# Auxiliary steps of a fused conv-attention kernel on other slots, with their PSUM work divided anew between three engines

### Which function is being tuned?

```python
q, k, v = wq @ xf, wk @ xf, wv @ xf                      # 32 channels, per image
x = x + wo @ (softmax(k^T q, axis=2) @ v^T)^T            # first layer ("conv")
t = tokens(x)                                            # [4, 1024, 64]
h = ln(t); Q, K, V = h @ Wq, h @ Wk, h @ Wv              # 8 heads of 64
t = t + concat(softmax(causal(Q K^T / 8)) @ V) @ Wo      # second layer
wx = batchnorm(ln(t) @ W^T) * gamma + beta               # third layer
y_i = sigmoid(wx_i + y_(i-1) @ V^T);  t = t + y          # 1024 steps, solved here by sweeps
```

### What does the change do?

The slots of the auxiliary steps move. Counted modulo the 18 slots of a unit, queries, outputs and transposed maxima stood at 4, 6, 8, 10, 12, 14, 16 and now stand at 2, 5, 9, 12, 14, 15, 17, so that four of seven come in odd slots, between one pair of scores and the next sums. For queries of the third unit on, ScalarE also copies the bank to SBUF in 32 bits, which frees it, and GpSimd subtracts there; the same is done for sums. The outputs are multiplied with the reciprocals by ScalarE in four activations of 64 columns each, where VectorE did it in one operation; VectorE still computes the reciprocals. A path for split sums that no slot used is dropped, and with it two GpSimd operations for each image in the layer norm. Slots for the keys, the layer norms and the third layer move by a few.

```diff
-CONV_MAXT_SLOTS, CONV_VALUES_SLOT, CONV_VALUES_SLOT_0 = (-4, 4), -2, 2
-QUERY_SLOTS, QUERY_SLOTS_1 = (-32, -28), (-27, -25)
-ATTN_MAXT_SLOT, OUTPUT_SLOTS, LAST_OUTPUT_SLOTS = -4, (12, 16, 24, 28), (12, 14, 24, 25)
+CONV_MAXT_SLOTS = (-4, 4)
+CONV_VALUES_SLOT = -2
+CONV_VALUES_SLOT_0 = 2
+QUERY_SLOTS = (-34, -31)
+QUERY_SLOTS_1 = (-27, -25)
+ATTN_MAXT_SLOT = -4
+OUTPUT_SLOTS = (15, 17, 27, 30)
+LAST_OUTPUT_SLOTS = (14, 17, 23, 24)
 FIRST_SLOT = -12
 
 
 
 LN1_GROUPS = ((0, 1), (1, 2), (2, B))
-LN1_SLOT, LN1_PACE = (22, 66, 96), (0, 1, 2)
-LN1_START_SLOT = (22, 75, 129)
-LN1_APPLY_SLOT = (23, 80, 144, 216)
-KEY_SLOTS = ((32, 34), (89, 93), (157, 161), (227, 231))
+LN1_SLOT = (22, 62, 96)
+LN1_PACE = (0, 1, 2)
+LN1_START_SLOT = (22, 74, 127)
+LN1_APPLY_SLOT = (23, 83, 144, 214)
+KEY_SLOTS = ((32, 35), (89, 93), (157, 161), (227, 229))
 MATRIX_SLOTS = (8, 10, 24, 26)
-LN3_SLOT = (153, 225, 297)
-LN3_PAIR_SLOT = 243
-LN3_THIRD_SLOT = 315
-LN3_TRANSPOSE_SLOTS, WX_SLOTS = (257, 263), (261, 267)
-
-LAST_STATS_SLOT = 349
+LN3_SLOT = (158, 230, 300)
+LN3_PAIR_SLOT = 244
+LN3_THIRD_SLOT = 316
+LN3_TRANSPOSE_SLOTS = (257, 263)
+WX_SLOTS = (265, 269)
+
+LAST_STATS_SLOT = 353
...
+                if late_queries(v):
+                    nc.tensor.wait_ge(s_queries_low, late_queries(v))
...
-                        nc.tensor.wait_ge(s_sums, 2 * (v - B - 1) + c + 1)
+                        nc.tensor.wait_ge(s_sums_out, 2 * (v - B - 1) + c + 1)
...
-                if whole(i):
-                    products = ((xh[b % 2][:, j, 0, :], e32, E_RING),)
-                else:
-                    x_hi, x_lo = xh_hi[b % 2][:, j, :], xh_lo[b % 2][:, j, :]
-                    products = ((x_hi, p_hi, P_RING), (x_lo, p_hi, P_RING), (x_hi, p_lo, P_RING))
-                for n, (x, p, ring) in enumerate(products):
-                    for r in range(2):
-                        last[r] = nc.tensor.matmul(sums_bank(c)[rows(r), cols], x, p[:, (i + r) % ring, src],
-                                                   start=opens and n == 0, stop=n == len(products) - 1,
-                                                   skip_group_check=True)
+                for r in range(2):
+                    last[r] = nc.tensor.matmul(sums_bank(c)[rows(r), cols], xh[b % 2][:, j, 0, :],
+                                               e32[:, (i + r) % E_RING, src], start=opens, stop=True,
+                                               skip_group_check=True)
...
-                nc.tensor.wait_ge(s_sums, n + 1)
+                nc.tensor.wait_ge(s_sums_low, n + 1)
...
+            if what == "outputs":
+                act_outputs(m)
...
             elif what == "queries":
-                nc.scalar.activation(q_hi[k // 2 % Q_RING][:, k % 2 * CW:(k % 2 + 1) * CW], bank[:],
-                                     ACT.Copy).then_inc(s_aux_cast, 1)
+                v, c = k // 2, k % 2
+                ins = nc.scalar.activation(q_hi[v % Q_RING][:, c * CW:(c + 1) * CW], bank[:], ACT.Copy)
+                if not late_queries(v):
+                    ins.then_inc(s_aux_cast, 1)
+                    return
+                if late_queries(v) > NC:
+                    nc.scalar.wait_ge(s_queries_low, late_queries(v) - 2 * NC + c + 1)
+                nc.scalar.wait_ge(s_aux_used, m)
+                nc.scalar.activation(q32[c][:], bank[:], ACT.Copy).then_inc(s_aux_used, 1)
...
-            nc.scalar.activation(o_hi[n % 2][:], sums_bank(c)[:], ACT.Copy).then_inc(s_sums_cast, 1)
+            nc.scalar.activation(o_hi[n % 2][:], sums_bank(c)[:], ACT.Copy)
+            nc.scalar.activation(o32[n % 2][:], sums_bank(c)[:], ACT.Copy).then_inc(s_sums_out, 1)
+
+        def act_outputs(m):
+
+            half = B * NC + AUXES[m][3]
+            i = half % S_RING
+            nc.scalar.wait_ge(s_added, half - S_RING + 1)
+            nc.scalar.wait_ge(s_recip, half + 1)
+            for t in range(TPC):
+                ins = nc.scalar.activation(scaled[:, i, t, :], aux_bank(m)[:, t * PO:t * PO + C], ACT.Identity,
+                                           scale=rden[:, i, t:t + 1])
+            ins.then_inc(s_aux_used, 1)
...
-            if what in SPLIT_AUXES:
+            if split_by_dve(m):
...
+            elif what == "queries" and not late_queries(k // 2):
                 v, cols = k // 2, slice(k % 2 * CW, (k % 2 + 1) * CW)
                 nc.vector.tensor_tensor(out=q_lo[v % Q_RING][:, cols], in0=bank[:], in1=q_hi[v % Q_RING][:, cols],
                                         op=ALU.subtract).then_inc(s_aux_used, 1)
...
-        def dve_scale(half, bank):
+        def dve_reciprocal(half, bank):
+            po = bank[:, 0:TPC * PO].rearrange("p (t c) -> p t c", c=PO)
+            nc.vector.reciprocal(rden[:, half % S_RING, :],
+                                 po[:, :, C:PO].rearrange("p t c -> p (t c)")).then_inc(s_recip, 1)
+            return po[:, :, 0:C]
+
+        def dve_conv_scale(half):
             i = half % S_RING
-            po = bank[:, 0:TPC * PO].rearrange("p (t c) -> p t c", c=PO)
-            nc.vector.reciprocal(rden[:, i, :], po[:, :, C:PO].rearrange("p t c -> p (t c)")).then_inc(s_recip, 1)
+            nc.vector.wait_ge(s_values, closed_by(half // NC, half % NC) + 1)
+            po = dve_reciprocal(half, OT[0])
             if half >= S_RING:
                 nc.vector.wait_ge(s_added, half - S_RING + 1)
             nc.vector.wait_ge(s_recip, half + 1)
-            return nc.vector.tensor_tensor(out=scaled[:, i, :, :], in0=po[:, :, 0:C],
-                                           in1=rden[:, i, :].unsqueeze(2).to_broadcast([P, TPC, C]), op=ALU.mult)
-
-        def dve_conv_scale(half):
-            nc.vector.wait_ge(s_values, closed_by(half // NC, half % NC) + 1)
-            dve_scale(half, OT[0]).then_inc(s_scaled, 1)
+            nc.vector.tensor_tensor(out=scaled[:, i, :, :], in0=po,
+                                    in1=rden[:, i, :].unsqueeze(2).to_broadcast([P, TPC, C]),
+                                    op=ALU.mult).then_inc(s_scaled, 1)
 
         def dve_outputs(m):
+            half = B * NC + AUXES[m][3]
             nc.vector.wait_ge(s_aux, m + 1)
-            dve_scale(B * NC + AUXES[m][3], aux_bank(m)).then_inc(s_aux_used, 1)
-
-        def dve_sums(n):
-
-            nc.vector.wait_ge(s_sums_cast, n + 1)
-            nc.vector.tensor_tensor(out=o_lo[n % 2][:], in0=sums_bank(n % NC)[:], in1=o_hi[n % 2][:],
-                                    op=ALU.subtract).then_inc(s_sums, 1)
+            if half - S_RING >= B * NC:
+                nc.vector.wait_ge(s_aux_used, AUX_OF["outputs", half - S_RING - B * NC] + 1)
+            dve_reciprocal(half, aux_bank(m))
 
...
-                for n in SUMS_AT.get(g, ()):
-                    dve_sums(n)
...
+        def pool_queries(m):
+            v, c = AUXES[m][3] // 2, AUXES[m][3] % 2
+            cols = slice(c * CW, (c + 1) * CW)
+            nc.gpsimd.wait_ge(s_aux_used, m + 1)
+            nc.gpsimd.tensor_tensor(out=q_lo[v % Q_RING][:, cols], in0=q32[c][:], in1=q_hi[v % Q_RING][:, cols],
+                                    op=ALU.subtract).then_inc(s_queries_low, 1)
+
+        def pool_sums(n):
+            nc.gpsimd.wait_ge(s_sums_out, n + 1)
+            nc.gpsimd.tensor_tensor(out=o_lo[n % 2][:], in0=o32[n % 2][:], in1=o_hi[n % 2][:],
+                                    op=ALU.subtract).then_inc(s_sums_low, 1)
...
-            pool_link(nc.gpsimd.tensor_copy(again, x))
-            pool_link(nc.gpsimd.tensor_copy(xh_hi[b % 2][:], x))
-            nc.gpsimd.tensor_tensor(out=xh_lo[b % 2][:], in0=x, in1=xh_hi[b % 2][:],
-                                    op=ALU.subtract).then_inc(s_xt, 1)
+            nc.gpsimd.tensor_copy(again, x).then_inc(s_xt, 1)
...
+                for n in SUMS_AT.get(g, ()):
+                    pool_sums(n)
...
+                for m in auxes_at(g):
+                    if AUXES[m][2] == "queries" and late_queries(AUXES[m][3] // 2):
+                        pool_queries(m)
...
+def late_queries(v):
+
+    n = [x for x in range(B, UNITS) if first_slot(x) + QUERY_SLOTS[0] >= RING_BEFORE]
+    return NC * (n.index(v) + 1) if v in n else 0
+
+
+def split_by_dve(m):
+    _, _, what, k = AUXES[m]
+    return what in SPLIT_AUXES and not (what == "queries" and late_queries(k // 2))
+
+
+AUX_CASTS_BY = [sum(split_by_dve(x) for x in range(m + 1)) for m in range(len(AUXES))]
...
```

More of the change, by code:

```diff
@@ L30 @@
 CONV_WHOLE = 4
-SPLIT_PAIRS = ()
 LN_EPS = 1e-5
@@ L126, in whole @@
 def whole(i):
-    n = i - first_slot(unit_of(i))
-    return n % CONV_WHOLE == CONV_WHOLE - 1 if unit_of(i) < B else n // 2 not in SPLIT_PAIRS
+    return unit_of(i) >= B or (i - first_slot(unit_of(i))) % CONV_WHOLE == CONV_WHOLE - 1
 def diagonals(i):
@@ L271, in build @@
         v_lo = [sb(f"values_low{i}", [P, NT, C], f16) for i in range(2)]
+        q32 = [sb(f"queries{i}", [P, CW]) for i in range(NC)]
+        o32 = [sb(f"sums{i}", [P, CW]) for i in range(2)]
```

(22 more changed lines are left out.)

### What did one profiled run look like?

How to read it: one execution, slowest core, us unless ns; L and a number is a source line. 1 busy time by engine, 2 the same in 40 slices (tenths; PEclk the granted TensorE clock), 3 DMA queues, 4 the chain that set the end, 5 groups by cost and what they waited for, 6 DMA issues and landing times.

```text
span 562.8 us, 12422 instructions
## 1 busy us (share of the span) xinstructions
PE 479.1 (85%) x4787; PEld 231.8 (41%) x4787; DVE 395.0 (70%) x912; ACT 300.8 (53%) x560; POOL 210.4 (37%) x359
## 2 busy tenths in 40 slices
PE   3699787999698989888998998999899989995884
PEld 1276555654243434334443443344344334342421
DVE  6878789786478786768667677676576787427755
ACT  2488786854345445444545444454445455563692
POOL 2967975723422223621222242163112223531003
PEclk9699999999899999999999998899899999998797
DMA  8300000000000000000000000000000000000001
GB/s 213 88 2 2 2 20 1 4 1 1 1 20 2 1 1 2 2 1 21 1 3 1 3 2 20 1 2 1 0 3 1 1 2 1 2 1 2 0 0 75
DMA packets 3721, 7.17 MB, mean 13 GB/s; under 512 B 1200, under 2 KB 1744, under 8 KB 3536
## 3 DMA queue, kind: packets, MB, share of 16 engines
q1 hardware_dynamic: 3216, 5.41, 3.9%
q10 hardware_dynamic: 448, 0.98, 0.6%
HBM read 4.15 MB, written 1.05 MB: 9 GB/s over the span
## 4 chain that ended last, share of the span: by engine, by line
PE 57%; DVE 31%; POOL 4%; issue 4%; ACT 2%; DMA 1%; DVEq 0%; SPq 0%; POOLq 0%; ACTq 0%
PE bank L600 16%; PE bank L535 11%; DVE attn_partial_max L937 11%; PE bank L506 6%; DVE conv_partial_max L931 3%; DVE queries_low L994 3%; DVE sums_low L1026 3%; PE bank L659 3%; PE bank L482 3%; PE bank L460 2%; PE bank L461 2%; DVE scaled_outputs L1012 2%; PE bank L559 2%; PE bank L662 1%; PE bank L475 1%
## 5 line engine op out<-in xcount | busy, mean ns | idle before, releaser
L805 ACT ACTIVATE probs<-bank 128x512 f32<-128x512 f32 x352 | 195.6, 600 | 195.5 <-PE bank L535 181.6
L937 DVE TENSOR_REDUCE attn_partial_max<-bank 128x1 f32<-128x512 f32 (+2 forms) x288 | 184.9, 683 | 50.2 <-PE bank L506 49.4
L600 PE MATMUL bank<-probs,ln_out 128*64 128x512 f32 (+3 forms) x768 | 157.7, 511 | 4.6 <-POOL probs L1307 4.5
L1307 POOL TENSOR_SCALAR_AFFINE_SELECT probs<-probs 128x256 f32<-128x256 f32 x128 | 49.6, 406 | 140.7 <-ACT probs L805 140.6
L1321 POOL TENSOR_TENSOR tokens<-scaled_outputs,tokens 128x256 f32<-128x256 f32 x71 | 51.6, 727 | 130.2 <-DVE scaled_outputs L1012 130.1
L600 PEld LDWEIGHTS bank<-probs,ln_out 128*64 128x64 f32 x768 | 42.7, 136 | 70.6 <-issue 55.3
L506 PE MATMUL bank<-attn_keys_high,queries_high 64*128 64x512 f16 (+3 forms) x384 | 61.2, 330 | 1.9 <-DVE values_low L990 0.7
L1299 POOL TENSOR_TENSOR probs_low<-probs,probs_high 128x512 f16<-128x512 f32 x48 | 54.8, 1158 | 19.3 <-ACT probs_high L809 18.9
L535 PE MATMUL bank<-queries_high,attn_keys_high 64*128 64x512 f16 (+3 forms) x384 | 61.2, 327 | 0.0
L535 PE MATMUL bank<-queries_high,attn_keys_low 64*128 64x512 f16 (+3 forms) x384 | 60.9, 325 | 0.0
L535 PE MATMUL bank<-queries_low,attn_keys_high 64*128 64x512 f16 (+3 forms) x384 | 60.9, 325 | 0.0
(11 more groups left out here) (198 smaller groups left out, 772.8 us busy)
## 6 DMA issues: line engine op xcount, KB each, us to landing
x_channels<-in_x_cm SPq DMA_DIRECT2D x6, 256.0 KB, 8.6
tokens<-in_x_tm SPq DMA_DIRECT2D x1, 1024.0 KB, 13.0
out<-ln_channels SPq DMA_DIRECT2D x4, 256.0 KB, 2.0
attn_weights<-in_attn_w ACTq DMA_DIRECT2D x1, 512.0 KB, 8.6
attn_keys_split<-attn_keys_high SPq DMA_DIRECT2D x4, 128.0 KB, 2.2
attn_keys_split<-attn_keys_low SPq DMA_DIRECT2D x4, 128.0 KB, 2.3
queries_high<-minus_max_rows SPq DMA_DIRECT2D x32, 2.0 KB
x_channels<-in_x_cm ACTq DMA_DIRECT2D x2, 128.0 KB, 3.1
```

The costliest lines, as they stand in the source:

```text
L600: last[r] = nc.tensor.matmul(sums_bank(c)[rows(r), cols], x, p[:, (i + r) % ring, src], start=opens and n == 0, stop=n == len(products) - ...
L805: ins = nc.scalar.activation(e32[:, i % E_RING, :], o[:], ACT.Exp, scale=scale)
L937: nc.vector.reduce_max(dst, o[:].rearrange("p (n w) -> p n w", n=n), AX).then_inc(s_prep_used, 1)
L1307: nc.gpsimd.affine_select(out=e, in_=e, pattern=[[0, 2], [1, P]], compare_op=ALU.is_ge, fill=0.0, base=0, channel_multiplier=-1).then_inc( ...
```

### How fast was the old version?

| what | value |
|---|---|
| median of three runs | 561.84 us |
| profiled execution, its own time | 564.71 us |
| profiled execution, span | 562.8 us |
| TensorE matmul busy | 479.1 us (85%) |
| VectorE busy | 395.0 us (70%) |
| ScalarE busy | 300.8 us (53%) |
| GpSimd busy | 210.4 us (37%) |
| chain that ended last | TensorE 57%, VectorE 31%, GpSimd 4%, ScalarE 2% |

### What did the forecast say?

TensorE was taken to set the pace, waiting about 30 us for the auxiliary bank or low parts; 562 - 24 (waits) - 1 (normalisation) + 2 (end) + 1 (ScalarE) = 540 us, 8 times in 10 between 527 and 556 us.

### What happened to the run time?

Run time went down by 7.3%.

The changed kernel takes 519.89 us (518.97 to 522.51, four runs) against 561.65 us before: a ratio of 0.9269, 95% interval 0.9228 to 0.931, or 42 us less. The forecast was 22 us less, with 527 us as the low end of its range.

A forecast was written before the change was run, and what follows sets the result against it.

The forecast's parts named there:

- 24 us of waits removed: TensorE's waits for the auxiliary bank or low parts, about 30 us, mostly at the output products: 24 us would go.
- 1 us at the layer norm: The normalisation before the keys loses two GpSimd passes, claimed to be worth about 1 us.
- 2 us at the end: At the very end an extra ScalarE copy, a longer GpSimd pass and four-step scaling, unhidden, cost about 2 us.
- 1 us for ScalarE: New small waits on ScalarE were claimed to cost about 1 us.
- The stretch: Between about 180 and 500 us TensorE was said to set the pace, with about 30 us of waits.
- Four fifths: Of the 30 us of TensorE's waits for the bank or low parts, 80% was expected to go, 24 us.
- The clock was taken as full: Granted clock read as 1.00 from 200 to 250 us, so the clock was claimed to give nothing more.
- The forecast's way to a slower kernel: ScalarE's added copies and scalings hold up scores 0.6 us at 64 output steps: 38 us more, 578 us; thought unlikely.
- Low parts queue behind maxima: On VectorE both low parts, of sums and queries, were said to queue behind two maxima of 683 ns each.

### Why the gain was twice the forecast

The main cause is what the forecast said, at a larger size: TensorE paced the 16 units of the second layer and stood idle in them for 41.7 us, and the change leaves 4.3 us of that. With the new slot numbers alone the kernel took 533.3 us (30 us less), with the new engines alone on the old slots 587.9 us (24 us more), with both 519.9 us. So the slots are the main cause, 30 of the 42 us. The layer norm's two operations are worth 3, and the new engines about 10, on top of the new slots. The forecast credited slots and engines together, and did not see that the engines on the old slots cost time. Those 24 us belong to three moved pieces of work together (low parts of sums, low parts of queries, scaling), and the queries alone on the old slots were not run.

The forecast of 22 us went by one sum, 24 us of waits removed, 1 us at the layer norm, less 2 us at the end and 1 us for ScalarE. In the profiled executions 43.9 us went. TensorE's idle time in the units gave 37.4 us where the sum had 24 (24 and 1, less 1), its busy time 9.7 us where the sum had nothing, and the two ends cost 3.1 us where it had 2. Point by point:

**The stretch was cut too short (mis-sized term).** The sum took TensorE's waits from 180 to 500 us, 30 us. The units run from 118.8 to 509.9 us, and their idle time is 41.7 us, of which 9.4 lie outside the stretch that was read. Below are the six largest waits of the kernel before over the whole of the units: the third, 4.5 us for a mask behind the layer norm, lies outside.

```profile
PE bank L659 <- DVE sums_low L1026: 15.4, 15, 1.4
PE bank L659 <- DVE queries_low L994: 13.7, 23, 1.0
PE bank L600 <- POOL probs L1307: 4.5, 1, 4.5
PE bank L460 <- DVE attn_keys_low L998: 2.1, 3, 0.8
PE bank L680 <- DVE queries_low L994: 2.0, 1, 2.0
PE bank L689 <- DVE queries_low L994: 1.9, 1, 1.9
```

**Four fifths was too careful (mis-sized term).** The forecast let 80% of the waits go; 37.4 of the 41.7 us went, 90%. The list repeats the same two collisions, 15 and 23 times in 16 units, and nothing in the profile gave a ground for a flat discount. What decides is what stands next to each moved step: with the output slots alone moved the kernel gained 6 us, with the query slots alone 3.5 us, with both 26 us.

**The clock was taken as full, and was not (the step that was wrong).** The forecast read the stretch from 200 to 250 us, at a granted clock of 1.00, and gave the clock nothing in all of the units. In four other stretches of ten microseconds there it was lower before the change; after it, every stretch from 110 to 460 us is at 1.00. Busy times by stretch in the kernel before, the granted clock third from the end:

```profile
140.00:150.00 10.00, 5.51 (x44) 2.73 (x42) 4.28 (x8) 2.51 (x5) 7.47 (x13) 0.83 0.01 2
340.00:350.00 10.00, 7.83 (x77) 3.81 (x75) 6.50 (x16) 4.51 (x9) 1.94 (x5) 0.89 0.03 8
350.00:360.00 10.00, 8.81 (x60) 3.10 (x56) 6.58 (x18) 4.42 (x8) 1.45 (x2) 0.77 0.09 20
400.00:410.00 10.00, 8.36 (x52) 3.18 (x52) 5.56 (x12) 3.90 (x8) 1.50 (x3) 0.83 0.01 2
```

The shortfalls, 0.17 + 0.11 + 0.23 + 0.17 of ten microseconds each, are up to 6.8 us of the 9.7 us by which TensorE's busy time fell. The other 3 us have no cause shown: the changed kernel with the old query slots was busy for 344.5 us, 4.7 us more, with no stretch of its units below 1.00. The shortfalls follow waits. The timeline of TensorE in the kernel before, at one of 2.0 us for a bank that the queries held: eight matmuls of L600 take 1.98 us at 351 us, and eight with as many columns in all take 1.08 us at 355 us, and a product of L506 that takes 0.39 us at full clock takes 0.60.

```profile
346.49 0.66 PE L680 MATMUL bank<-constants,ln_out 128*128 128x128 f32 x4 [1.99 <-DVE queries_low L994]
347.07 1.31 PE L600 MATMUL bank<-probs,ln_out 128*64 128x512 f32 x4
...
349.05 0.60 PE L506 MATMUL bank<-attn_keys_high,queries_high 64*128 64x512 f16 x1
...
351.03 1.98 PE L600 MATMUL bank<-probs,ln_out 128*64 128x384 f32 x8
...
355.21 1.08 PE L600 MATMUL bank<-probs,ln_out 128*64 128x256 f32 x8
```

The same came after the waits of 4.5 and 1.9 us, and after none of the short ones at the outputs (1.4 us at most). The clock's two levels, 1.2 and 2.4 GHz, are in these rows as durations that nearly double. Waits put into the changed kernel, by idle work on GpSimd ahead of the masks, show that waits do this: seven waits, 30.0 us in all, made its 16 units 40.3 us longer, of which 11.0 us are busy time, and their mean clock fell from 1.00 to 0.96. The Trainium skill's page "TensorE: Matmul & The Clock Gate" (section on HAM oscillation) says that idle gaps between groups of matmuls throw the clock back to its lower level. The traces agree for six of these seven waits.

No run shows which length is enough, and length alone does not decide. Of the seven, one of 3.2 us was followed by four matmuls of L600 in 1.98 us, and another of 3.2 us by the same four in 1.08 us, with the clock at 1.00 in the ten microseconds around it. With output and query slots both moved, a wait of 3.7 us was followed by no lower clock; with the output slots alone moved, the eight matmuls after a wait of 1.4 us took 1.70 us for 1.08. With the layer norm's two operations left out of the kernel before, the same wait of 2.0 us was there and every stretch from 150 to 390 us stayed at 1.00. So how much of the 6.8 us every execution of the kernel before pays is not shown either.

**The layer norm's two operations were worth 3 to 4 us, not 1.** With them left out of the kernel before it took 559.5 for 563.6 us; with them left out on the new slots, 530.1 for 533.3 us. They take 0.61 + 1.15 us in GpSimd's queue, ahead of masks and of the key transposes, both of which TensorE waits for. On the new slots the wait at the transposes fell from 3.4 to 1.5 us, and the clock right after it rose from 0.84 to 1.00. On the old slots the wait for the mask fell from 4.5 to 2.6 us and the clock behind it stayed at 0.83; the 3.0 us of busy time that also went are not tied to the operations by any run.

**The cost at the end was right.** What follows the last sums grew from 52.9 to 54.6 us, against 2 us forecast. (The 683 ns that the forecast took for VectorE's subtraction are the row maxima's; the subtraction's own mean is 681.) With sums and scaling given back to VectorE it was 52.2 us (516.2 - 464.0).

**ScalarE was right as a risk.** The forecast's way to a slower kernel was ScalarE holding the scores up, 38 us. ScalarE is busy 74% of the span, but in the changed kernel the list of TensorE's waits has none at the scores. The danger is real but small: with all steps of the pairs of heads in even slots the kernel took 529.6 us, 10 us more, and such waits appear (4.6 us). The larger danger was one that the forecast did not name: the longer route of the low part of the sums. It is 0.62 + 1.15 us where it was 0.68 us, and with the outputs close behind the sums, and all else as changed, the kernel took 560.1 us and TensorE waited 34.3 us for it. The Trainium skill's page "PSUM — Partial Sum Buffer" (section "The four PSUM rules") says that GpSimd has no access to PSUM, which would be why the extra copy is there; no run here tests it.

**What stood in VectorE's queue.** In the kernel before one such moment reads as below (VectorE's row maxima, then the two low parts, then the outputs' first product), 2.5 us from the start of the maxima to the product. Low parts queue behind maxima as the forecast said.

```profile
245.84 1.29 DVE L937 TENSOR_REDUCE attn_partial_max<-bank 128x1 f32<-128x512 f32 x2 [0.74 <-PE bank L506]
...
247.04 0.68 DVE L1026 TENSOR_TENSOR sums_low<-bank,sums_high 128x512 f16<-128x512 f32 x1
...
247.64 0.68 DVE L994 TENSOR_TENSOR queries_low<-bank,queries_high 128x512 f16<-128x512 f32 x1
...
248.38 0.20 PE L659 MATMUL bank<-value_matrix_high,sums_high 64*128 64x65 f16 x1 [0.98 <-DVE queries_low L994]
```

On the new slots, taking the sums and the scaling off VectorE changed nothing that can be measured (518.8 us with both still on it, 519.9 without); taking the queries off it was worth 7 us in the changed kernel (526.6 us without) and 11 us with the sums and scaling still on VectorE (530.1 to 518.8).

### What carries over to other kernels?

When one engine paces a software pipeline, count its idle time over the whole stage and not over a convenient middle, and look at the granted clock in every short stretch: a wait of a few microseconds costs itself and then, in most of the cases here, slow matmuls. For each user of a shared buffer and each producer ahead of a fixed slot, write down the distance in slots and the length of the route; moving one user alone may only move the wait to the next, and giving a step to an idle but slower engine pays only where the schedule leaves it the distance.

### What was not expected of the hardware?

- After waits of 4.5, 2.0 and 1.9 us TensorE ran for some microseconds at the lower clock, and seven waits of 30.0 us in all cost 11.0 us of busy time beyond themselves. Waits of 3.2 and 3.7 us were also seen with no lower clock behind them, and one of 1.4 us with it.
- A ScalarE scaling of 128x64 elements from PSUM takes 323 ns where an exponential of 128x512 takes 607, and four in a row 0.93 to 0.98 us: pieces an eighth as large cost over half as much.
- A GpSimd subtraction of 128x512 with a 16-bit result takes 1158 ns, the same whether it makes the low part of probabilities, sums or queries; VectorE's, with one operand in PSUM, 681 ns.
